# The convolution kernel's powers, transposes and products, moved from the first stage to the first layer's routed experts

## The chip, the core and the metric

One Trainium2 chip, of which the kernel uses one core. A core has five engines that run their own instruction streams and wait for each other through semaphores: TensorE (PE; its weight loads are listed as PEld), VectorE (DVE), ScalarE (ACT), GpSimd (POOL) and SyncE (SP), which here only issues DMA transfers. The metric is the device time of one execution in microseconds (us); less is better.

## The reference

Two layers on 32 x 256 tokens of 128 values. Layer 0: a normalisation, attention with 16 heads, and a mixture of 8 experts of which each token uses two, plus a shared expert. Layer 1: a convolution along the 256 positions, and a mixture of 8 experts of which each token uses one. The change touches the kernel of that convolution, which depends on weights alone:

```python
dt = jnp.exp(log_dt)                       # (128,)
dtA = (A_re + 1j * A_im) * dt[:, None]     # (128, 64)
Ct = (C_re + 1j * C_im) * (jnp.exp(dtA) - 1.0) / A
P = jnp.exp(dtA[:, :, None] * jnp.arange(L))
K = 2.0 * jnp.einsum('hn,hnl->hl', Ct, P).real   # (128, 256)
y = causal_convolution(x, K) + x * D
```

In the kernel 256 = 16 x 16: position l = 16 i + j, and exp(dtA l) is a product of a power for 16 i and one for j. So a table of 2 x 16 complex powers (the `pair` tile, 128 x 4096 values) is doubled up from four exponentials, each of its 32 slices is transposed so that the 64 modes lie on the partitions, and 16 products of 128 x 128 give K, eight channels each. D is added where l is 0.

## The kernel before

The program runs in four stages with a barrier between two of them: `first` (the first layer's normalisation, router, gate, choice of experts, places in the lots, and the convolution kernel K), `attention`, `grouped` (layer 0's routed experts), and `shared_and_last` (the shared expert and layer 1).

**`first`.** VectorE measures and normalises 16 groups of four token tiles (`measure`, `normalise`), one group behind the other; POOL takes the inverse roots; TensorE transposes a group (`turn`, L610), multiplies it with the router's first weights (`make_hidden`, L618) and makes logits (`make_logits`, L626). K is woven in by hand. On VectorE: arguments and exponents ahead of `measure(0)`; `begin_powers` (L425 to L446, the first steps and the coefficients) between `measure(0)` and `measure(1)`; `double(0)` to `double(2)` (L452 to L463) behind the last `normalise`; then `choose_first` (L486, L487); `double(3)`; and `choose_two` (from L491), `place_two` and `weigh_two`, one dependent chain of small operations to the stage's end. ScalarE's exponential of the logits (L378) stands between `choose_first` and `choose_two`. On TensorE: the gate's product (L645), 32 transposes of the table (`turn_pair`, L587), the counting of chosen experts (L1045, L1046), then 32 products (`multiply`: 16 for K and 16 that add D). ScalarE copies the transposes and products from PSUM, and SyncE stores K in eight transfers (`store_kernel`, L272).

**`grouped`.** The chosen tokens lie in 75 lots; `staggered` runs 75 steps, and each engine's stream has a step's pieces in a fixed order. A lot has 256 tokens, every fifth one (t % 5 == 4) has 128. In iteration i:
- TensorE: `turn(i)` (two transposes of 128 tokens, L1216), `make_hidden(i - 1)` (the up product, four of 128 x 256, L1226; needs `take_x(i - 1)`), `make_out(i - 2)` (the down product, eight of 128 x 128, L1238). A float32 product is two records in the trace, a transpose is one.
- VectorE: `take_x(i)` (PSUM to SBUF, L1163), `put_y(i - 2)` (bias and weight, L1170 and L1175, waits for the down product), `weigh(i)` (four tiny operations, L1142 to L1151).
- ScalarE: `activate(i)` (L1263). GpSimd: `send(i)`, the result rows by indirect DMA (L1193).
- SyncE: `load_own(t)` copies the lot's expert weights, 578 KB, within SBUF (L1107, when lot t - 4 is done), and `load_rows(t + 2)` fetches the tokens (L1119).

Of the kernel before, what the change touches and what calls it, by code (L numbers as in the profile page):

```python
# [17 lines left out]
ALU = mybir.AluOpType  # L18
# [3 lines left out]
P = 128  # L22
# [23 lines left out]
KPAD = P + T  # L46
WCOLS = E + 2
# [97 lines left out]
def build(nc, a, out):  # L145
    with ExitStack() as ctx:
# [37 lines left out]

        m["hsum"] = sb("hsum", [HG, B])
# [12 lines left out]
def first(nc, a, m, out):  # L198
# [9 lines left out]
    L2 = 2 * LOW  # L208
    QUADS = L2 // 4
    ROUNDS = 4  # L210
    PRODUCT_BANK = (7, 5, 6, 7)
    LOADS = 8
    COUNTS = (1, 2)
    with ExitStack() as ctx:
        def sb(name, shape, dt=F32):
            return ctx.enter_context(nc.sbuf_tensor(name, shape, dt))

        s4 = sb("s4", [P, 4 * NS + 2])
        small = sb("small", [P, 16, NS])
        base = [sb(f"base{i}", [P, 2, NS]) for i in range(5)]  # L220
        steps = sb("steps", [P, 4, 2, 2, NS])
        squares = sb("squares", [P, 2, 2, NS])
        cross = sb("cross", [P, 2, LOW // 2, 2, NS])
        pair = sb("pair", [P, 2, LOW, 2, NS])
        pairT = sb("pairT", [P, 2, D, LOW])
        dcol = sb("dcol", [P, 8, LOW])
        pick = sb("pick", [P, LOW, 8, LOW])
        product = sb("product", [P, LOW, P])
# [19 lines left out]
        spare = cross[:, :, :, :, :].rearrange("p a b c n -> p (a b c n)")  # L248
# [8 lines left out]
            ("s4_loaded", "cst_loaded", "rows_loaded", "w_loaded", "dt", "args", "expo", "sine", "pair", "pick",  # L257
                "dcol", "turned_pair", "copied", "product", "product_out", "zeroed", "cleaned", "blank", "chain",
                "ones", "power", "moments", "rstd", "xn_ready", "turned", "xT_ready", "hidden_ready", "relu_ready", "tri",
                "gelu_done", "logits", "routed", "weighed", "gate", "gated", "mask", "counts") + tuple(f"x{i}" for i in range(LOADS))))  # L260
        are, aim, cre, cim = (s4[:, NS * i:NS * (i + 1)] for i in range(4))
        log_dt, skip = s4[:, 4 * NS:4 * NS + 1], s4[:, 4 * NS + 1:4 * NS + 2]
# [4 lines left out]
        def store_kernel(sp):  # L267

            sp.wait_ge(sem["product_out"], ROUNDS)
            for h in range(8):  # L270
                own = slice(LOW * h, LOW * h + LOW)
                sp.dma_start(m["kernel_dram"][h::8, 0:T].rearrange("g (i j) -> i g j", j=LOW),  # L272
                                 product[own, :, own]).then_inc(m["kernel_stored"], 16)

        @block.sync
        def _(sp):
            sp.dma_start(s4[:, :], a["s4"]).then_inc(sem["s4_loaded"], 16)
# [14 lines left out]
            store_kernel(sp)  # L292
            sp.wait_ge(m["kernel_stored"], 16 * (1 + 8))

        @block.gpsimd
        def _(pool):
# [6 lines left out]
            pool.memset(pick[:, :, :, :], 0.0).then_inc(sem["pick"], 1)  # L303
# [3 lines left out]
            pool.wait_ge(sem["pick"], 1)  # L307
            pool.wait_ge(sem["ones"], 1)
            pool.wait_ge(sem["cst_loaded"], 16)
            pool.tensor_copy(pick[:, :, :, LOW - 1], ident.rearrange("p (g h) -> p g h", g=LOW))\  # L310
                .then_inc(sem["pick"], 1)
# [7 lines left out]
        def _(act):  # L319
# [10 lines left out]
            act.activation(base[0][:, :, :], base[0][:, :, :], ACT.Exp).then_inc(sem["expo"], 1)  # L330
            act.wait_ge(sem["args"], 2)
            act.activation(base[1][:, :, :], base[1][:, :, :], ACT.Sin)
            act.activation(base[2][:, :, :], base[2][:, :, :], ACT.Sin).then_inc(sem["sine"], 1)
# [5 lines left out]

            def take_pair(q):  # L340
                act.wait_ge(sem["turned_pair"], q + 1)
                k = 4 * q % LOW
                act.copy(pairT[:, 4 * q // LOW, :, k:k + 4].rearrange("p h l -> p l h"),
                         ps[:, 5 + q % 2, :].rearrange("p (l h) -> p l h", l=4)).then_inc(sem["copied"], 1)

            def take_product(r):
                act.wait_ge(sem["product"], r + 1)
                act.copy(product[:, 4 * r:4 * r + 4, :],
                         ps[:, PRODUCT_BANK[r], :].rearrange("p (g c) -> p g c", c=P)).then_inc(sem["product_out"], 1)

# [1797 lines left out]
```

## Time and profile before

| what | us |
|---|---|
| timed runs, median (lowest to highest of 3) | 1225.61 (1224.37 to 1226.07) |
| the profiled execution | 1229.95 |
| its span, first to last instruction | 1228.2 |
| TensorE busy (share of the span) | 1106.0 (90%) |
| VectorE busy | 833.0 (68%) |
| GpSimd busy | 714.0 (58%) |
| ScalarE busy | 644.6 (52%) |

`first` lasts to about 100 us, `attention` to 467, `grouped` to 740 and `shared_and_last` to the end. A busy share over the whole span mixes stages with different limits; what a change in one stage is worth is read in that stage. The view by stretches gives each engine's busy time in a chosen piece of the span; the view in order of time lists instructions with their start, their length, their line, and in brackets how long the engine sat idle before them and what ended that. Neighbouring equal instructions are merged, with their count.

### The profile page before, as it was taken

How to read it: one execution, taken by the hardware profiler on the slowest of the kernel's cores; microseconds unless marked ns; L12 is line 12 of the kernel's file. 1: busy time of each engine (PE TensorE's matmuls, PEld its weight loads, DVE VectorE, ACT ScalarE, POOL GpSimd, SP SyncE). 2: the span in 40 equal slices, each digit the busy share in tenths (PEclk: the TensorE clock that was granted, in tenths of full speed). 3: DMA queues.
4: the chain of work that ended last, by engine and by line, in shares of the span. 5: the costliest groups of instructions: out<-in, count | busy, mean ns of one | idle time of the engine just before them, and what ended most of it. 6: DMA issues, size and time to landing. Idle time of an engine off the chain costs nothing. (4 is left out here: it accounts for less than half of the span.)

```text
span 1228.2 us, 25601 instructions
## 1 busy us (share of the span) xinstructions
PE 1106.0 (90%) x9245; PEld 798.1 (65%) x9245; DVE 833.0 (68%) x2593; ACT 644.6 (52%) x1069; POOL 714.0 (58%) x899
## 2 busy tenths in 40 slices
PE   3953999999999987999999999999879999899994
PEld 2642555555555546999999977777546676667773
DVE  8997788888888843545544537888684488864442
ACT  4940777777777762444444453655523365543330
POOL 3303778888878761555555442334438477638886
PEclk9965999999999987999999999999889999999998
DMA  9905000000000014777777744124149112265543
GB/s 324 361 0 187 24 24 24 28 28 28 28 26 24 28 37 161 245 252 255 246 245 252 248 143 122 58 69 137 40 135 302 49 58 64 75 233 73 71 55 30
DMA packets 107641, 147.05 MB, mean 120 GB/s; under 512 B 13900, under 2 KB 85772, under 8 KB 107388
## 3 DMA queue, kind: packets, MB, share of 16 engines
q1 hardware_dynamic: 86880, 118.34, 28.8%
q0 software_dynamic: 19680, 26.04, 9.1%
q8 instruction: 74, 1.21, 0.4%
q10 hardware_dynamic: 956, 1.04, 0.3%
q14 instruction: 51, 0.42, 0.1%
HBM read 54.97 MB, written 46.02 MB: 82 GB/s over the span
## 5 line engine op out<-in xcount | busy, mean ns | idle before, releaser
L863 ACT ACTIVATE probs<-ps 128x1024 f32<-128x1024 f32 x256 | 254.5, 1025 | 114.2 <-PE ps L772 111.1
L1065 POOL DMA_INDIRECT slots<-rowbuf,slots x192 | 206.8, 1077 | 62.1 <-issue 36.3
L1193 POOL DMA_INDIRECT y<-slot_y,where x135 | 129.2, 957 | 142.8 <-DVE slot_y L1175 118.3
L1263 ACT ACTIVATE slot_h<-ps,own 128x256 f32<-128x256 f32 x300 | 115.6, 450 | 134.3 <-PE ps L1226 134.3
L789 PE MATMUL ps<-probs,vext 128*32 128x256 f32 x2048 | 138.8, 389 | 3.2 <-issue 3.2
L1226 PE MATMUL ps<-slot_x,own 128*128 128x256 f32 x600 | 132.2, 364 | 2.0 <-issue 2.0
L1238 PEld LDWEIGHTS ps<-own,slot_h 128*128 128x128 f32 x1080 | 131.1, 192 | 3.0
L1238 PE MATMUL ps<-own,slot_h 128*128 128x128 f32 x1080 | 132.5, 275 | 0.0
L1746 ACT ACTIVATE h<-ps,packs 128x512 f32<-128x512 f32 x128 | 85.6, 686 | 88.8 <-PE ps L1574 86.3
L1574 PE MATMUL ps<-xT,packs 128*128 128x512 f32 x256 | 121.4, 613 | 12.0 <-ACT h L1746 12.0
L1524 POOL DMA_INDIRECT out<-xT,where x64 | 99.1, 1549 | 22.5 <-issue 12.8
L1226 PEld LDWEIGHTS ps<-slot_x,own 128*128 128x128 f32 x600 | 102.9, 194 | 12.6 <-issue 2.4
L1170 DVE TENSOR_TENSOR slot_y<-ps,own 128x256 f32<-128x256 f32 (+1 forms) x75 | 29.9, 398 | 114.1 <-PE ps L1238 114.1
L772 PE MATMUL ps<-q_stackT,k_stackT 32*128 32x256 f16 x1024 | 89.0, 276 | 6.0 <-ACT probs L863 2.7
L789 PEld LDWEIGHTS ps<-probs,vext 128*32 128x32 f32 x2048 | 54.0, 110 | 53.3 <-issue 24.6
L1574 PEld LDWEIGHTS ps<-xT,packs 128*128 128x128 f32 x256 | 46.6, 194 | 62.8 <-issue 42.3
L1492 POOL TENSOR_TENSOR roots_n<-spread_n,power 128x8 f32<-128x8 f32 x16 | 31.9, 1996 | 92.3 <-DVE spread_n L2016 92.3
L772 PEld LDWEIGHTS ps<-q_stackT,k_stackT 32*128 32x128 f16 x1024 | 25.6, 92 | 73.6 <-issue 46.1
L878 POOL TENSOR_TENSOR factor<-root 128x64 f32<-128x64 f32 x96 | 31.3, 326 | 63.5 <-DVEq L944 57.6
L1584 PE MATMUL ps<-packs,h 128*128 128x128 f32 x512 | 63.2, 284 | 3.7 <-DVE result L1897 3.7
L1661 PE MATMUL ps<-pack,h 128*128 128x128 f32 x512 | 64.2, 286 | 2.2 <-ACTq L1799 2.2
L1584 PEld LDWEIGHTS ps<-packs,h 128*128 128x128 f32 x512 | 61.3, 200 | 4.8 <-issue 4.8
(319 smaller groups left out, 2190.7 us busy)
## 6 DMA issues: line engine op xcount, KB each, us to landing
own<-packs SPq DMA_DIRECT2D x75, 578.0 KB, 3.4
toeplitz<-conv_kernel SPq DMA_DIRECT2D x16, 1024.0 KB, 7.1
slots<-blank SPq DMA_DIRECT2D x25, 528.0 KB, 15.3
routed<-y SPq DMA_DIRECT2D x32, 256.0 KB, 3.1
slot_rows<-slots SPq DMA_DIRECT2D x60, 132.0 KB
packs<-in_experts SPq DMA_DIRECT2D x1, 4624.0 KB, 14.2
packs<-in_experts SPq DMA_DIRECT2D x8, 578.0 KB, 7.1
xT<-slots SPq DMA_DIRECT2D x16, 264.0 KB
```

What stands on the lines that cost most here:

```text
L772: ins = pe.matmul(ps[:, 2 * (p % 2) + j, kt * T:kt * T + T], stackT[1][rows, b % 2, g, kt * P:kt * P + P], stackT[0][rows, b % 2, g, :], s ...
L789: ins = pe.matmul(ps[32 * r:32 * r + 32, PV[pair], 0:T], vext[:, first:first + VW], probs[:, (2 * g + r // 2) % 4, r % 2, kt, :], start=(k ...
L863: act.activation(probs[:, p % 4, :, :, :].rearrange("p j k t -> p j (k t)"), ps[:, 2 * (p % 2):2 * (p % 2) + 2, :], ACT.Exp, scale=DK ** - ...
L1065: return pool.indirect_dma_start(m["slot_dram"][layer], bass.IndirectOffsetOnAxis(ap=where, axis=0), m["rowbuf"][:, tile, :], None)
L1193: pool.indirect_dma_start(m["y_dram"][layer], bass.IndirectOffsetOnAxis(ap=where[:, j, h:h + 1], axis=0), y[:, j, h, :], None).then_inc(se ...
L1226: ins = pe.matmul(ps[:, 2 * (j % 2) + k // 2, (k % 2) * n:(k % 2) * n + n], own[:, j, P * k:P * k + P], xs[:, j % 2, 0:n], start=True, sto ...
L1238: ins = pe.matmul(ps[:, 6 + j % 2, P * h:P * h + P], hidden[:, j % 2, k, P * h:P * h + P], own[:, j, n:n + D], start=(k == 0), stop=(k == ...
L1263: ins = act.activation(hidden[:, j % 2, k, 0:n], ps[:, 2 * (j % 2) + k // 2, (k % 2) * n:(k % 2) * n + n], act_func, bias=own[:, j, P_BIAS ...
L1524: pool.indirect_dma_start(out, bass.IndirectOffsetOnAxis(ap=where[:, r % SENDS, k:k + 1], axis=0), routed[:, r % SENDS, k, :], None, compu ...
L1574: pe.matmul(ps[:, n % 3, :], own[:, P * k:P * k + P], x, start=True, stop=True).then_inc(sem["upped"], 1)
L1584: ins = pe.matmul(ps[:, SHARED_OUT, P * t:P * t + P], hidden[:, g % 2, k, P * t:P * t + P], pack[:, n:n + D], start=(k == 0), stop=(k == K ...
L1746: act.activation(hidden[:, g % 2, k, :], ps[:, n % 3, :], ACT.Gelu_apprx_tanh, bias=own[:, P_BIAS + k:P_BIAS + k + 1]).then_inc(sem["hidde ...
```

## The change

The arguments and exponentials of K stay in `first`, in a tile `seed` that lives on. Everything behind them goes to `grouped`, steps `FIRST_POWER`, `FIRST_TURN`, `FIRST_PRODUCT` = 1, 24, 42:
- VectorE: `power(t)` in steps 1 to 18, as the last piece of an iteration, behind `weigh(t)` and ahead of `take_x(t + 1)`. Steps 1 to 3 have the first steps and the coefficients; 4 to 12 the doublings 0 to 2, three steps each (squaring, four multiplications, two additions); 13 to 18 doubling 3, one instruction a step.
- TensorE: in steps 24 to 39 two transposes of the table, in steps 42 to 49 two products, both inside `turn(t)` ahead of the lot's own transposes, into a free half of the same PSUM bank. The 16 products that add D are gone.
- ScalarE: `take_pair(t)` copies the two transposes, behind `activate(t - 1)`. VectorE: `take_product(t)`, behind `take_x(t)`, adds D and writes the product to SBUF.
- SyncE: at step 58, behind `load_rows(60)`, the eight stores of K.

The new tiles lie in memory that other stages use (`rowbuf`, `h`, `blank`), and some tiles of the last stage now lie in `seed`.

```diff
@@ first, vector
             coefficients()
             measure(0)
-            begin_powers()
             for g in range(1, GROUPS):
                 measure(g)
                 normalise(g - 1)
             normalise(GROUPS - 1)
-            for i in range(3):
-                double(i)
             dve.wait_ge(sem["logits"], GROUPS)
             choose_first()
-            double(3)
-            dve.engine_nop().then_inc(sem["pair"], 1)
             choose_two()
@@ first, tensor
-            for q in range(QUADS):
-                turn_pair(q)
             pe.wait_ge(sem["tri"], 1)
             count(pe, m, sem, chosen, ones16, COUNTS)
-            for r in range(ROUNDS):
-                multiply(r)
@@ first, sync
-            store_kernel(sp)
-            sp.wait_ge(m["kernel_stored"], 16 * (1 + 8))
+            sp.wait_ge(m["kernel_stored"], 16)
@@ grouped, sync
                 if t + 2 < STEPS:
                     load_rows(t + 2)
+                if t == FIRST_PRODUCT + LOW:
+                    store_kernel()
@@ grouped, vector
+            def power(t, j):
+                k = t - FIRST_POWER
+                if k == 0:
+                    first_steps()
+                elif k == 1:
+                    divided()
+                elif k == 2:
+                    scaled()
+                elif 3 <= k < 12:
+                    i, piece = divmod(k - 3, 3)
+                    if piece == 0:
+                        square(i)
+                    elif piece == 1:
+                        times(i, 0, 0)
+                        times(i, 0, 1)
+                        times(i, 1, 0)
+                        times(i, 1, 1)
+                    else:
+                        joined(i, 0)
+                        joined(i, 1)
+                elif 12 <= k < 16:
+                    times(3, (k - 12) // 2, k % 2)
...
-            staggered([(take_x, 0), (put_y, 2), (weigh, 0)])
+            staggered([(take_x, 0), (take_product, 0), (put_y, 2), (weigh, 0), (power, 0)])
@@ grouped, tensor, in turn(t, j)
                 pe.wait_ge(sem["x_ready"], t + 1)
+                if FIRST_TURN + 2 <= t < FIRST_TURN + LOW + 2:
+                    pe.wait_ge(sem["pair_taken"], t - FIRST_TURN - 1)
...
+                if turned_pairs(t):
+                    pe.wait_ge(sem["pair"], 1)
+                    for k in range(2):
+                        n = 2 * (t - FIRST_TURN) + k
+                        pe.transpose(ps[:, 4 + j % 2, LOT + P * k:LOT + P * k + P],
...
+                if multiplied(t):
+                    pe.wait_ge(sem["pair_taken"], LOW)
+                    for k in range(2):
...
+                        pe.matmul(ps[:, 4 + j % 2, LOT + P * k:LOT + P * k + P], hi, lo, start=True, stop=True)
@@ grouped, scalar
-            staggered([(activate, 0)])
+            staggered([(activate, 1), (take_pair, 0)])
```

VectorE at the end of `first`, before (L457 to L463 are the last doubling, L486 and L487 `choose_first`, L491 the start of `choose_two`; the names are output<-inputs and the shape):

```order
L463 TENSOR_TENSOR pair<-pair,cross 128x2x4x64
L486 TENSOR_REDUCE v<-ps 128x64
L487 TENSOR_TENSOR z<-ps,v 128x512
L457 TENSOR_TENSOR pair<-pair,steps 128x1024
L458 TENSOR_TENSOR cross<-pair,steps 128x1024
L457 TENSOR_TENSOR pair<-pair,steps 128x1024
L458 TENSOR_TENSOR cross<-pair,steps 128x1024
L462 TENSOR_TENSOR pair<-pair,cross 128x2x8x64
L463 TENSOR_TENSOR pair<-pair,cross 128x2x8x64
L572 ISA
L491 TENSOR_REDUCE v<-z 128x64
```

The last doubling stands between `choose_first` and `choose_two`. The same place now, with the last normalisations ahead of it:

```order
L390 TENSOR_SCALAR rstd<-mv 128x4
L396 TENSOR_SCALAR rowbuf<-stream,mv,rstd 128x128 x8
L401 TENSOR_REDUCE v<-ps 128x64
L402 TENSOR_TENSOR z<-ps,v 128x512
L406 TENSOR_REDUCE v<-z 128x64
L407 RECIPROCAL v<-v 128x64
```

`choose_two` now follows `choose_first` with nothing between them.

VectorE in `grouped`, iteration 11, before (L1163 is `take_x`, L1170 and L1175 `put_y`, L1142 to L1151 `weigh`):

```order
L1163 COPY slot_x<-ps 128x256
L1170 TENSOR_TENSOR slot_y<-ps,own 128x128
L1175 TENSOR_SCALAR slot_y<-slot_y,weight 128x128
L1142 TENSOR_SCALAR first<-slot_rows,table 128x2
L1146 SCALAR_TENSOR_TENSOR where<-first,slot_rows 128x2
L1148 TENSOR_TENSOR weight<-first,slot_rows 128x2
L1151 TENSOR_TENSOR weight<-weight,slot_rows 128x2
L1163 COPY slot_x<-ps 128x256
```

Nothing stands between `weigh(11)` and `take_x(12)`. And now (`rowbuf` holds the table, `blank` the lot's tokens):

```order
L1067 COPY blank<-ps 128x256
L1074 TENSOR_TENSOR slot_y<-ps,own 128x128
L1079 TENSOR_SCALAR slot_y<-slot_y,weight 128x128
L1046 TENSOR_SCALAR first<-slot_rows,table 128x2
L1050 SCALAR_TENSOR_TENSOR where<-first,slot_rows 128x2
L1052 TENSOR_TENSOR weight<-first,slot_rows 128x2
L1055 TENSOR_TENSOR weight<-weight,slot_rows 128x2
L1133 TENSOR_TENSOR rowbuf<-rowbuf 128x512 x4
L1067 COPY blank<-ps 128x256
```

Four multiplications of 128 x 512 of the third doubling have come between the two.

SyncE at step 58, now (L1007 and L1008 are `load_own`, L1020 `load_rows`, L998 the store):

```order
L1008 DMA own<-packs 128x1156
L1020 DMA slot_rows<-slots 128x264
L998 DMA conv_kernel<-rowbuf 16x16x16 x8
L1007 TENSOR_LOAD table_int
L1007 ISA x2
L1008 ISA
L1008 DMA own<-packs 128x1156
```

The eight transfers of the store went out in `first` before; they now stand ahead of the weights of step 59.

## Rows read from the trace of the kernel before

**Rows 1.** View by stretches: length, busy us per engine, TensorE's granted clock, DMA share, GB/s.
```profile
62.00:70.00 8.00, 0.00 (x0) 0.00 (x0) 7.90 (x10) 3.14 (x5) 0.00 (x0) 0.55 0.00 1
...
520.00:700.00 180.00, 179.97 (x1295) 170.93 (x1294) 90.94 (x416) 83.15 (x216) 91.89 (x96) 1.00 0.72 248
```

**Rows 2.** Order of time, first stage, start: start us, us, engine, line, operation [idle before].
```profile
11.82 0.29 DVE L425 TENSOR_TENSOR steps<-base 128x128 f32<-128x128 f32 x1
...
15.49 0.87 DVE L469 BATCH_NORM_STATS2 stats<-stream 128x6 f32<-128x128 f32 x4
...
18.14 1.09 PE L610 MATMUL ps<-cst,rowbuf 128*128 128x128 f32 x4 [18.14 <-DVE rowbuf L481]
```

**Rows 3.** Order of time, first stage, end.
```profile
59.14 1.95 PE L626 MATMUL ps<-wr,hidden 33*128 33x8 f32 x16
...
64.55 0.63 ACT L378 ACTIVATE z<-z 128x512 f32<-128x512 f32 x1
...
71.21 0.68 DVE L491 TENSOR_REDUCE v<-z 128x64 f32<-128x512 f32 x1
...
82.14 0.38 PE L1045 MATMUL ps<-chosen,tri 128*128 128x512 f16 x1 [2.16 <-DVE chosen L498]
```

**Rows 4.** Order of time, TensorE in the routed experts, one step.
```profile
481.85 0.38 PE L1216 MATMUL ps<-cst,slot_rows 128*128 128x128 f32 x2
...
482.07 1.89 PE L1226 MATMUL ps<-slot_x,own 128*128 128x256 f32 x8
...
483.80 1.95 PE L1238 MATMUL ps<-own,slot_h 128*128 128x128 f32 x16
...
485.58 0.27 PE L1216 MATMUL ps<-cst,slot_rows 128*128 128x128 f32 x1
```

**Rows 5.** Groups by line: count, busy us, mean ns of one, idle before and its releaser.
```profile
L1170 DVE TENSOR_TENSOR slot_y<-ps,own 128x256 f32<-128x256 f32 (+1 forms) x75 | 29.9, 398 | 114.1 <-PE ps L1238 114.1
...
L1216 PE MATMUL ps<-cst,slot_rows 128*128 128x128 f32 x135 | 27.7, 280 | 4.0 <-DMA slot_rows<-slots 4.0
```

**Rows 6.** Order of time, VectorE's doublings of the table, first stage.
```profile
55.76 0.42 DVE L457 TENSOR_TENSOR pair<-pair,steps 128x256 f32<-128x256 f32 x1
...
58.76 0.69 DVE L457 TENSOR_TENSOR pair<-pair,steps 128x512 f32<-128x512 f32 x1
...
69.95 1.22 DVE L463 TENSOR_TENSOR pair<-pair,cross 128x1024 f32<-128x1024 f32 x1
```

**Rows 7.** Order of time, routed experts: `take_x` (L1163), then the up product's weights (PEld L1226).
```profile
483.58 0.42 DVE L1163 COPY slot_x<-ps 128x256 f32<-128x256 f32 x1
...
487.31 0.29 DVE L1163 COPY slot_x<-ps 128x128 f32<-128x128 f32 x1
...
489.31 0.97 PEld L1226 LDWEIGHTS ps<-slot_x,own 128*128 128x128 f32 x8
...
490.92 0.42 DVE L1163 COPY slot_x<-ps 128x256 f32<-128x256 f32 x1
...
492.21 1.60 PEld L1226 LDWEIGHTS ps<-slot_x,own 128*128 128x128 f32 x8
...
493.85 0.42 DVE L1163 COPY slot_x<-ps 128x256 f32<-128x256 f32 x1
...
495.05 1.60 PEld L1226 LDWEIGHTS ps<-slot_x,own 128*128 128x128 f32 x8
...
496.34 0.42 DVE L1163 COPY slot_x<-ps 128x256 f32<-128x256 f32 x1
...
498.78 1.60 PEld L1226 LDWEIGHTS ps<-slot_x,own 128*128 128x128 f32 x8
```

**Rows 8.** Order of time, SyncE's issues; last row from the DMA view: median us to landing.
```profile
92.16 3.77 SPq L272 DMA_DIRECT2D conv_kernel<-product  x8
...
483.31 0.49 SPq L1107 DMA_DIRECT2D own<-packs  x1
...
own<-packs SPq DMA_DIRECT2D x75, 578.0 KB, 3.4
```

More of the change, by code:

```diff
@@ L46 @@
 KPAD = P + T
+S_DT, S_SKIP = 4 * NS, 4 * NS + 1
+S_BASE = S_SKIP + LOW
+S_INV = S_BASE + 3 * 2 * NS
+S_END = S_INV + NS
 WCOLS = E + 2
@@ L216, in sb @@
             return ctx.enter_context(nc.sbuf_tensor(name, shape, dt))
[L218 to L228, printed above, removed]
+        seed = m["seed"]
+        spread = seed[:, S_BASE:S_INV].rearrange("p (i b n) -> p i b n", i=3, b=2)
+        decay, phase, cosine = (spread[:, i, :, :] for i in range(3))
+        turns, scratch = sb("turns", [P, 2, NS]), sb("scratch", [P, 2, NS])
+        spare = sb("spare", [P, 2 * TILES * E + (STEPS + HALF_LOTS) * E])
         dt1 = sb("dt1", [P, 1])
@@ L265, in first @@
         columns = lambda g: slice(g * GN, g * GN + GN)
[L267 to L273, printed above, removed]
         @block.sync
         def _(sp):
-            sp.dma_start(s4[:, :], a["s4"]).then_inc(sem["s4_loaded"], 16)
+            sp.dma_start(seed[:, 0:S_BASE], a["s4"]).then_inc(sem["s4_loaded"], 16)
             for i in range(LOADS):
@@ L411, in _ @@
[L411 to L413 removed]
+            ts(cosine, cosine, edge, -edge, ALU.min, ALU.max)
+            ts(phase, phase, edge, -edge, ALU.min, ALU.max).then_inc(sem["args"], 1)
             def coefficients():
[L416 to L419 removed]
@@ L448, in double @@
[L448 to L463 removed]
+                inverse = seed[:, S_INV:S_END]
@@ L1176, in put_y @@
                 ins.then_inc(sem["y_ready"], 1)
+            c = Chain(dve, sem["powers"])
+            tt, ts, stt = dve.tensor_tensor, dve.tensor_scalar, dve.scalar_tensor_tensor
+            are, aim, cre, cim = (seed[:, NS * i:NS * (i + 1)] for i in range(4))
+            spread = seed[:, S_BASE:S_INV].rearrange("p (i b n) -> p i b n", i=3, b=2)
+            decay, phase, cosine = (spread[:, i, :, :] for i in range(3))
+            inverse = seed[:, S_INV:S_END]
+            s = lambda i: small[:, i, :]
@@ new lines, in divided @@
+            def divided():
+                ei = steps[:, 0, 0, 1, :]
+                c.did(tt(s(6), s(2), are, ALU.mult))
+                c.did(tt(s(7), ei, aim, ALU.mult))
+                c.did(tt(s(8), ei, are, ALU.mult))
+                c.link(tt(s(9), s(2), aim, ALU.mult))
+                c.did(tt(s(6), s(6), s(7), ALU.add))
+                c.link(tt(s(8), s(8), s(9), ALU.subtract))
+                c.did(tt(s(6), s(6), inverse, ALU.mult))
+                c.link(tt(s(8), s(8), inverse, ALU.mult))
@@ new lines, in _, with square, times @@
+            known = lambda n: slice(LOW - n, LOW)
+            new = lambda n: slice(LOW - 2 * n, LOW - n)
+            def square(i):
+                c.did(tt(squares[:, :, :, :], steps[:, i], steps[:, i], ALU.mult))
+                c.link(stt(steps[:, i + 1, :, 1, :], steps[:, i, :, 0, :], 2.0, steps[:, i, :, 1, :], ALU.mult, ALU.mult))
+                c.link(tt(steps[:, i + 1, :, 0, :], squares[:, :, 0, :], squares[:, :, 1, :], ALU.subtract))
+            def times(i, part, turn):
+                n = 2 ** i
+                factor = steps[:, i, part, turn, :].unsqueeze(1).unsqueeze(1).broadcast_to([P, n, 2, NS])
+                to = cross[:, part, 0:n, :, :] if turn else pair[:, part, new(n), :, :]
+                c.link(tt(to, pair[:, part, known(n), :, :], factor, ALU.mult))
```

202 lines of the change are left out of this document (87 added, 115 removed).

## The prediction

> **What bounds the kernel now.** I read the view by stretches first: between 520 and 700 us, inside the routed experts, TensorE is busy 179.97 of 180 us while VectorE is busy 90.94 [rows 1]. So that stage ends when TensorE ends, and whatever is added to TensorE there is added to the time, whereas VectorE has half its time free. Then I read the order of time in the first stage. There VectorE sets the pace at the start: TensorE's first transpose at 18.14 us had waited for VectorE's normalised rows [rows 2]. It sets it again at the end: the logits are complete at 61.09 (59.14 + 1.95) and ScalarE's exponentials at 65.18, but VectorE takes them up only at 71.21, because it is still doubling the table of powers [rows 3].
>
> **What the first stage loses.** Two pieces of VectorE work go. (1) `begin_powers` runs from 11.82 to 15.49 between the first and the second group's statistics [rows 2]: 3.67 us. The second group's statistics, the first normalised rows and TensorE's start all follow it in order, so TensorE's whole chain moves forward 3.67 us. The input tiles are no new limit: in the order of time no statistics waited for one. (2) `double` and the rest between the last normalised row and `choose_two`. What is late next there is ScalarE's exponential, whose end hangs on the gate product and two table loads behind TensorE's last logits: 65.18 - 3.67 = 61.51. `choose_two` can thus begin at about 61.55 instead of 71.21, a gain of 9.66, of which (1) is a part. The rest of the stage is one VectorE chain and keeps its length but for one thing: TensorE will have idled from about 58 to 72 us before it counts the chosen experts. In eight idle us its mean granted clock was 0.55 [rows 1], that is the lower of its two levels, 1.2 of 2.4 GHz, for most of them. The first of the two counting products is a record of 0.38 us [rows 3]; if both doubled in full that would be 0.76, if they don't nothing, and I take 0.4, since a record's length includes some that the next one covers. ScalarE's copies, the 32 transposes and 32 products on TensorE and the store's issues on SyncE go too, but they lay beside VectorE's chain. Sum for the first stage: **-9.3 us**, from -9.7 (counting stays fast) to -8.1 (counting doubled, and an allowance of 0.8 us for TensorE's slow first microseconds, which may fall otherwise once it starts earlier).
>
> **What TensorE gains in the routed experts.** In steps 24 to 39 two 128-wide transposes a step, in steps 42 to 49 two 128-wide products a step. Price by spacing, since TensorE is full: two transposes take 481.85 to 482.07, so 0.11 each; sixteen records of the down product take 483.80 to 485.58, so 0.111 a record and two records, 0.222, for one product [rows 4]. 32 x 0.11 = 3.5 and 16 x 0.222 = 3.55: **+7.1 us**. Less is excluded by the 0.03 us of idle time in 180. The other end is the mean length of a record, 280 ns [rows 5], for 32 transposes and 32 records: 17.9. I take the spacing, because these instructions stand between the same neighbours. The extra waits on TensorE (the pair copied, the product taken) are on work two steps old and cost nothing; ScalarE's copies and VectorE's product additions fall where those engines wait for TensorE today.
>
> That mean of 280 ns is where a rule speaks against the change. The Trainium skill (TensorE: Matmul & The Clock Gate, Part 4) puts one transpose at about 275 ns in a kernel; here records that long start 0.11 us apart, so it is a length and not a price. By it the transposes alone would be 8.8 us, and the whole +5.7.
>
> **What VectorE's pieces cost.** VectorE has time, but not everywhere. Its idle time lies before `put_y`, where it waits for the down product. A piece stands behind `weigh` and ahead of the next `take_x`, whose result the next up product needs. From `take_x`'s end to the up product's first weights there are, by step modulo 5 (the last of five is a half lot): after steps 2, 7, 12, 17 1.58 us (484.00 to 485.58, to the transpose just ahead); after 3, 8, 13, 18 1.71 (487.60 to 489.31); after 4, 9, 14 0.87 (491.34 to 492.21); after 5, 10, 15 0.78 (494.27 to 495.05); after 6, 11, 16 2.02 (496.76 to 498.78) [rows 4, 7]. Only the part of a piece above that stalls TensorE. Durations by width: 0.29 us for 128, 0.42 for 256, 0.69 for 512, 1.22 for 1024 columns, and at most 0.04 between an instruction and one that waits for it (69.95 + 1.22 to 71.21); I take 0.03 [rows 2, 3, 6]. The sixteen 64-wide ones of steps 2 and 3 come to 8 x 0.18 = 1.5 a step by rows 2 (twenty in 3.67). So:
> - step 4, a squaring (0.42 + 2 x 0.29, the first two overlapping), 0.97 against 0.87: 0.10; step 5, four 128-wide, 1.28 against 0.78: 0.50
> - step 8, four 256-wide, 1.80 against 1.71: 0.09; step 9, two, 0.90 against 0.87: 0.03
> - step 10, a squaring, 0.97 against 0.78: 0.19; step 11, four 512-wide, 2.88 against 2.02: 0.86
> - steps 14 and 15, one 1024-wide each, 1.25 against 0.87 and 0.78: 0.38 and 0.47
> - all others fit (steps 2, 3, 12, 13, 16 to 18: 1.25 to 1.5 against 1.58 to 2.02).
>
> Together **+2.6 us**. Bounds: 0 if the slack is larger than the rows say (VectorE was never made late there); 4.1 if each handover to TensorE after a late VectorE costs 0.15 more in these eight steps and the two closest ones (2 and 12).
>
> **The store on SyncE.** The eight issues take 3.77 us [rows 8] and now stand in front of the expert weights of step 59. Step 59 is a half lot. An earlier half lot's weights were asked for at 483.31, landed in 3.4 us and were used at 489.31 [rows 7, 8]: 2.6 us to spare. Late by the whole 3.77, they would cost 1.2; but SyncE's own part of a step is two issues of half a microsecond, and the idle rest of the step takes up most of the store. I take 0; the upper end is 3.0, below.
>
> **Sum:** -9.3 + 7.1 + 2.6 + 0 = +0.4 us. The rows come from an execution of 1229.95 us; against it that is 1230.35. The median of the three timed runs is 1225.61, 4.3 lower, and the difference carries over: **1226.0 us**. About 0.2%, 2.5 us, is what a measurement of this kernel can tell from no change, so this is no change.
>
> **Rivals.**
> - *The pieces cost VectorE nothing.* For it: VectorE waits 114.1 us for the down product in 75 steps, 1.5 each [rows 5], and a stall in one step loosens the next. Against: the wait is ahead of `put_y`, not behind it. Then -9.3 to -9.7 + 7.1, -2.2 to -2.6: 1223.0 to 1223.4, on the border of what can be told.
> - *The weights of step 59 wait behind the store.* Its place is SyncE at step 58, its point the 2.6 us: if the eight issues and their 2048 runs of 64 bytes hold the weights up for the whole store and 1.8 us more (3.77 + 1.8 = 5.6, 3.0 over the point), TensorE stands 3.0 us: 1229.0, slower. Against: the issues alone make 1.2 at the most. No row shows anything queued behind that store, since nothing was. The Trainium skill (DMA: Bandwidth & Descriptors, Why small descriptors are slow) names a fixed cost per small piece towards HBM; that speaks for this rival, and no row here prices it next to other transfers.
> - *VectorE stalls far more.* If only half of each slack can be used, the same subtraction over all steps gives some 10.6 in place of 2.6: 1234.0. Slower too. Against: the slack runs from an end to a start that the trace shows.
> - *TensorE's additions cost their length:* 17.9 in place of 7.1, 1236.8. The spacing rows speak against it.
> - *The moved work hides wholly* (what the change is said to do, "beside" the experts): -9.3, 1216.3. It would need gaps on TensorE in steps 24 to 49; rows 1 show none.
>
> **Chances.** The forecast (1224 to 1228.5) 0.53; no stalls 0.18; weights behind the store 0.10; far more stalls 0.08; length as price 0.04; hidden wholly 0.07. All low ends of the sum's terms together give 1223.0, all high ends 1231.7. Range: from 1222.5, below the no-stall case, to 1230.5, above the store's; left out are the hidden case and the two dearest. Faster by over 0.2%: the hidden case and two thirds of the no-stall case, 0.19. Slower: the store, the stalls, the length and the upper edge of the forecast, 0.24. Within: 0.57.
>
> **What would show it.** `choose_two` beginning near 61.6 in place of 71.2 us, right behind ScalarE's exponentials, shows the first term. TensorE busy without a gap in steps 24 to 49, with five steps longer by ten transposes, shows the second. Idle time of TensorE ahead of the up product, released by VectorE's `take_x`, in steps 5, 11, 14 and 15 and nowhere else shows the third; a single gap near step 59 released by a DMA would show the store. I am wrong if TensorE slows its clock in the experts' stage, or if the first stage shortens by much more or less than 9 us.

## The result, and the profile after

| | median us | lowest to highest | runs |
|---|---|---|---|
| before | 1225.65 | 1223.43 to 1229.97 | 20 |
| changed | 1228.70 | 1225.44 to 1231.21 | 20 |

The ratio is 1.003, with an interval of 1.0022 to 1.0038: slower, by 3.05 us by the medians (2.7 to 4.7 by the interval). The forecast was 1226.0, no change. The time lies inside the stated range (1222.5 to 1230.5), but just above the forecast's own case (1224 to 1228.5), and the prediction gave "slower" 0.24. So the large terms were nearly right and something of 2 to 3 us was missing. The profiled execution of the changed kernel took 1229.86 us, its span is 1228.1.

**The first stage** does what the first step says. In order of time:

```profile
14.55 1.09 PE L496 MATMUL ps<-cst,rowbuf 128*128 128x128 f32 x4 [14.55 <-DVE rowbuf L396]
...
57.75 0.69 DVE L401 TENSOR_REDUCE v<-ps 128x64 f32<-128x512 f32 x1 [8.22 <-PE ps L512]
...
61.17 0.63 ACT L346 ACTIVATE z<-z 128x512 f32<-128x512 f32 x1
61.84 0.69 DVE L406 TENSOR_REDUCE v<-z 128x64 f32<-128x512 f32 x1 [2.67 <-ACT z L346]
...
72.77 0.59 PE L925 MATMUL ps<-chosen,tri 128*128 128x512 f16 x1 [14.67 <-DVE chosen L413]
```

These answer to [rows 2, 3]. TensorE starts 3.59 us earlier (14.55 against 18.14). VectorE, which never waited there before, now waits 8.22 us for TensorE's last logits and 2.67 us for ScalarE's exponentials; `choose_two` begins at 61.84 in place of 71.21. The counting product takes 0.59 us, not 0.38: TensorE had idled 14.67 us ahead of it, and the granted clock there is 0.50, the lower level (1.2 GHz), where it was 1.00 before. Attention's first product starts at 93.96 instead of 102.98, 9.02 us earlier. Before:

```profile
102.98 2.05 PE L731 MATMUL ps<-wqkv,xT 128*128 128x256 f32 x4 [11.48 <-DMA wo<-in_wo]
```

**In the routed experts** the view by stretches shows against [rows 1] that TensorE is no longer full:

```profile
520.00:700.00 180.00, 179.18 (x1295) 170.04 (x1294) 95.68 (x419) 86.55 (x220) 90.12 (x92) 1.00 0.69 237
```

Two kinds of gap do that, and they differ in what ends them. The first kind stands earlier, behind the pieces of the powers. TensorE at three such places (compare [rows 4], where the up product L1226 follows without a gap):

```profile
504.09 0.38 PE L1232 MATMUL ps<-cst,slot_rows 128*128 128x128 f32 x2
504.47 1.99 PE L1242 MATMUL ps<-blank,own 128*128 128x256 f32 x8
...
508.09 0.38 PE L1232 MATMUL ps<-cst,slot_rows 128*128 128x128 f32 x2
508.87 1.99 PE L1242 MATMUL ps<-blank,own 128*128 128x256 f32 x8 [0.40 <-DVE blank L1067]
...
519.00 0.38 PE L1232 MATMUL ps<-cst,slot_rows 128*128 128x128 f32 x2
519.68 1.99 PE L1242 MATMUL ps<-blank,own 128*128 128x256 f32 x8 [0.29 <-DVE blank L1067]
```

and VectorE ahead of the second of them:

```profile
505.49 2.87 DVE L1133 TENSOR_TENSOR rowbuf<-rowbuf 128x512 f32<-128x512 f32 x4
508.39 0.42 DVE L1067 COPY blank<-ps 128x256 f32<-128x256 f32 x1
```

`take_x` starts when the four multiplications of step 11 are done (2.87 us; the prediction had 2.88), and the up product waits for it. Where an up product normally begins 0.22 us after the two transposes ahead of it, here 0.38, 0.78 and 0.68 us pass. The second kind stands late, from step 51 on:

```profile
675.39 0.38 PE L1232 MATMUL ps<-cst,slot_rows 128*128 128x128 f32 x2
676.34 1.13 PE L1242 MATMUL ps<-blank,own 128*128 128x128 f32 x8 [0.56 <-issue]
...
699.39 1.99 PE L1242 MATMUL ps<-blank,own 128*128 128x256 f32 x8 [0.26 <-DVE blank L1067]
...
703.71 1.99 PE L1242 MATMUL ps<-blank,own 128*128 128x256 f32 x8 [0.32 <-DVE blank L1067]
```

The first is the half lot of step 59, whose weights stand behind the store on SyncE (answers to [rows 8]):

```profile
666.21 0.50 SPq L1008 DMA_DIRECT2D own<-packs  x1
...
667.38 4.72 SPq L998 DMA_DIRECT2D conv_kernel<-rowbuf  x8
672.87 0.50 SPq L1008 DMA_DIRECT2D own<-packs  x1
```

The eight issues take 4.72 us here, against 3.77 in the first stage, and the weights of step 59 are asked for at 672.87, right behind them. From there they take no longer than others (the view of transfers, 672.5 to 674 us; last the us to landing), so what is late is the request:

```profile
own<-packs SPq DMA_DIRECT2D x1, 578.0 KB, 3.4
```

The two waits on `take_x` after 699 us are not VectorE's work: VectorE itself waited there for GpSimd's sends to land, first at `weigh`, 2.05 us before and 2.76 now:

```profile
699.74 0.23 DVE L1142 TENSOR_SCALAR first<-slot_rows,table 128x2 f32<-128x2 f32 x1 [2.05 <-POOLq L1200]
...
702.62 0.23 DVE L1046 TENSOR_SCALAR first<-slot_rows,table 128x2 f32<-128x2 f32 x1 [2.76 <-POOLq L1200]
```

**A ledger.** Since each step of the experts ends with the down product, the start of the i-th group of down products (counted from 0) on TensorE, changed minus before, tells where time goes. Its first entry, before and then changed:

```profile
480.06 1.95 PE L1238 MATMUL ps<-own,slot_h 128*128 128x128 f32 x16
...
471.51 1.98 PE L1254 MATMUL ps<-own,slot_h 128*128 128x128 f32 x16
```

In the profile of the changed kernel it is -8.55 us at the first, -8.52 at 3, -5.98 at 18 (the powers: 2.54), -5.99 at 21, -2.48 at 39 (transposes), +1.08 at 47 (products), +1.14 at 57, +1.93 at 59 (store), +3.01 at 73. Everything below is read with this ledger, to about 0.01 us.

After the experts the two first profiles are no measure. Between 902 and 917 us, in the last stage, the profile of before holds a late product at a granted clock of 0.54 (the lower level for most of it), ahead of which TensorE waits 3.75 us:

```profile
909.95 6.73 PE L1584 MATMUL ps<-packs,h 128*128 128x128 f32 x32 [3.75 <-DVE result L1897]
```

In the changed kernel the same product waits 1.47 us and takes 3.81, at a granted clock of 1.00:

```profile
912.49 3.81 PE L1609 MATMUL ps<-packs,h 128*128 128x128 f32 x32 [1.47 <-DVE result L1922]
```

The difference falls by 5.2 us there, which is why the two spans are equal (1228.2 and 1228.1) while the medians are 3 us apart. That product belongs to neither kernel (e5, below). The tiles that the change moved in the last stage show no price either: from down product 73 to the end of the span it takes 497.2 to 500.9 us in the ten profiles of changed kernels and 497.9 to 502.3 in the four others.

### The profile page after: what moved, and what is told of

The parts are those of the page before. It is cut to its first block and busy times, and to the rows that moved or that the text cites. A ratio compares the mean times of both kernels' runs of the same rounds, so it can differ in the third digit from the quotient of the medians.

```text
span 1228.1 us, 25569 instructions
## 1 busy us (share of the span) xinstructions
PE 1097.3 (89%) x9213; PEld 786.7 (64%) x9213; DVE 831.8 (68%) x2607; ACT 642.5 (52%) x1073; POOL 718.0 (58%) x897
## 5 line engine op out<-in xcount | busy, mean ns | idle before, releaser
L1193 POOL DMA_INDIRECT y<-slot_y,where x135 | 134.0, 992 | 147.9 <-DVE slot_y L1079 118.9
L1242 PE MATMUL ps<-blank,own 128*128 128x256 f32 x600 | 131.9, 363 | 4.1 <-DVE blank L1067 3.3
L1242 PEld LDWEIGHTS ps<-blank,own 128*128 128x128 f32 x600 | 102.0, 192 | 16.5 <-DVE blank L1067 5.7
L611 PE MATMUL ps<-wqkv,xT 128*128 128x256 f32 x128 | 39.9, 438 | 25.2 <-DMA wo<-in_wo 20.2
L1686 PEld LDWEIGHTS ps<-pack,h 128*128 128x128 f32 x512 | 60.2, 196 | 3.6 <-ACTq L1824 3.1
```

Source lines behind the costliest of these rows:

```text
L1193: pool.indirect_dma_start(m["y_dram"][layer], bass.IndirectOffsetOnAxis(ap=where[:, j, h:h + 1], axis=0), y[:, j, h, :], None).then_inc(se ...
L1242: ins = pe.matmul(ps[:, 2 * (j % 2) + k // 2, (k % 2) * n:(k % 2) * n + n], own[:, j, P * k:P * k + P], xs[:, j % 2, 0:n], start=True, sto ...
L1686: ins = pe.matmul(ps[:, 4, P * t:P * t + P], hidden[:, g % 2, k, P * t:P * t + P], pack0[:, n:n + D], start=(k == 0), stop=(k == KI - 1))
```

## The experiments

e1 to e4 ran on one chip, e5 to e8 on another, e9 to e11 on a third and e12 on a fourth, each beside runs of the kernel before. "Lead" is how much earlier than in the first profile of before (480.06 us) the first down product starts; "stalls" is the ledger's change from down product 3 to 18, "additions" from 21 to 47, "store" from 57 to 59, "late" the rest from 47 to 73.

| run | median us, before beside it | ratio, interval | lead | stalls | additions | store | late |
|---|---|---|---|---|---|---|---|
| changed | 1228.70, 1225.65 | 1.003 (1.0022, 1.0038) | 8.55 | 2.54 | 7.07 | 0.79 | 1.14 |
| e9, changed again | 1228.89, 1226.31 | 1.0018 (1.0006, 1.003) | 7.72 | 2.31 | 7.07 | 0.57 | 2.53 |
| e1 | 1226.63, 1224.70 | 1.0017 (1.0002, 1.0033) | 10.91 | 0 | 7.07 | 0.90 | 2.63 |
| e2 | 1229.78, 1224.70 | 1.004 (1.0023, 1.0057) | 6.85 | 2.42 | 7.07 | 0 | 0.94 |
| e3 | 1217.23, 1224.70 | 0.9929 (0.9908, 0.9949) | 8.87 | 0 | 0 | 0.92 | 0.24 |
| e4 | 1235.23, 1224.70 | 1.0088 (1.0065, 1.0112) | 8.54 | 2.32 | 14.14 | 0.93 | 0.46 |
| e5, before again | 1226.02 (one run), 1224.85 | | -0.40 | 0 | 0 | 0 | 0 |
| e6 | 1227.30, 1224.85 | 1.0018 (1.0008, 1.0028) | 8.71 | 0.02 | 7.08 | 0 | 3.51 |
| e7 | 1225.31, 1224.85 | 1.0003 (0.9988, 1.0017) | 10.38 | 0 | 7.07 | 0.48 | 0.67 |
| e8 | 1224.61, 1224.85 | 0.9993 (0.9982, 1.0004) | 4.26 | 0 | 0 | 0 | 0 |
| e10 | 1226.56, 1226.31 | 1.0003 (0.999, 1.0015) | 7.24 | 0.04 | 7.07 | 0 | 2.91 |
| e11 | 1228.18, 1226.31 | 1.0007 (0.9991, 1.0024) | 0.14 | 0 | 0 | 0 | 0 |
| e12 | 1226.11, 1225.69 | 1.0009 (0.9994, 1.0023) | 11.03 | 0 | 7.07 | 0 | 2.02 |

In e12 the additions lie four steps sooner and are taken from there; a further wait of 0.75 us at its step 13 stands in no column.

**e1: the pieces at another place.**

```diff
-staggered([(take_x, 0), (take_product, 0), (put_y, 2), (weigh, 0), (power, 0)])
+staggered([(take_x, 0), (take_product, 0), (power, 0), (put_y, 2), (weigh, 0)])
```

> The pieces of the powers stand ahead of VectorE's put_y, in front of its wait for the down product, and no longer behind weigh. In the profile of the changed kernel TensorE lost 2.57 us to late take_x between its steps 3 and 16 (the down product's lead over before fell from 8.55 to 5.98). Theory 1 (the pieces stall TensorE only by where they stand): these stalls go, 1228.7 - 2.6 = 1226.1, and the up products of steps 4 to 16 follow without a gap. Theory 2 (VectorE's work as such is what costs, wherever it stands, since a late put_y holds up GpSimd's sends): the time stays within 1 us of 1228.7.

The stalls went from 2.54 to 0.00 us. VectorE and TensorE in order of time, the piece of step 11 again:

```profile
500.14 2.86 DVE L1133 TENSOR_TENSOR rowbuf<-rowbuf 128x512 f32<-128x512 f32 x4
503.03 0.29 DVE L1074 TENSOR_TENSOR slot_y<-ps,own 128x128 f32<-128x128 f32 x1
...
504.17 0.42 DVE L1067 COPY blank<-ps 128x256 f32<-128x256 f32 x1
```

```profile
504.58 0.38 PE L1232 MATMUL ps<-cst,slot_rows 128*128 128x128 f32 x2
504.80 1.89 PE L1242 MATMUL ps<-blank,own 128*128 128x256 f32 x8
```

The same 2.86 us now fall where VectorE would wait for the down product; `take_x` is done at 504.59, and the up product follows its transposes at 0.22 us. By the ledger theory 1 holds. The times alone don't show it: the median is 2.1 us under the changed kernel's, but by the ratios e1 is 1.6 us better than the changed kernel's first measurement and 0.1 better than its second (e9), and the intervals overlap.

**e2 and e6: the store at another place.** In e2 the eight issues stand behind the loop; e6 has the pieces as in e1 and one issue in each of the steps 58 to 65.

```diff
-                if t == FIRST_PRODUCT + LOW:
-                    store_kernel()
+            store_kernel()                                    # e2, behind the loop
+                if 0 <= t - FIRST_PRODUCT - LOW < 8:          # e6, in the loop
+                    store_part(t - FIRST_PRODUCT - LOW)
```

> The eight stores of the convolution kernel go out after SyncE's last load, not at step 58. In the profile of the changed kernel TensorE lost 0.05 us before step 56's down product and 0.80 us before step 58's, beside the store. Theory 1 (the store held the weights or rows up): the loss of 0.85 us goes and nothing comes for it, 1227.9, and no gap stands there. Theory 2 (the gap there is chance): 1228.7 and a gap may still stand in the same place. Rival 3: the store now lengthens the end of the stage, 3.77 us of issues and their landing, 1229 to 1233.

> The pieces of the powers ahead of put_y, and the eight stores one to a step, in steps 58 to 65, each behind load_rows. Theory 1 (eight issues in a row held up the next loads; one a step fits into SyncE's idle time): no gap of TensorE of 0.8 to 0.9 us at step 58; then grouped costs 7.1 us more than before and chance, and the time is 1224.7 to 1226.0, the same as before within what can be told. Theory 2 (the 64-byte pieces slow the weights' transfer wherever they go): TensorE's waits in steps 58 to 66 add up to the same 0.9 us or more, 1226.6.

In both the gap of step 59 is gone, and so it is in e10 and e12, whose store is the last as well; in the five profiles with eight issues in a row at step 58 it is 0.57 to 0.93. So the row of issues ahead of one load is what costs: theory 1 of both for this gap. The third theory for e2, a longer end of the stage, is out by the profile: the next stage's first product comes 0.08 us later than the ledger's last entry says, and 0.07 in the changed kernel. (In e7, whose store is spread like that of e6, 0.48 us stand one step later, which leaves a part for the pieces themselves possible.) The time of e6 is above its forecast, by late transfers elsewhere (3.51 us). The time of e2 is 5.1 us above before and doesn't fit: its ledger, at 3.58 us, explains 3.6 of them, inside the interval of 2.8 to 7.0, and a small lead (6.85) is part of that; e10 with the same store is level with before. The rest is taken for scatter, and that is not shown.

**e3: the first stage alone.** `power`, `take_product` and the waits on them are out, and `turned_pairs` and `multiplied` always false. So it leaves out K from the powers on, and stores what lies in the tile.

> The changed kernel without the convolution kernel's powers, transposes, copies and products: nothing of them is computed in the routed experts either; the arguments and exponentials and the eight stores stay. So it is the kernel before with the work of the first stage taken out, and the store in the experts. Attention should begin 9.0 us earlier than before, at 91.3 us. Theory 1 (the gain in the first stage is kept to the end): 1225.65 - 9.0 + 0.85 for the store = 1217.5. Theory 2 (attention gives 2.1 us of it back, as in the one profile of the changed kernel, where its lead fell from 9.03 to 6.87 us): 1219.6. Theory 3 (attention gives back about 1, the part that GpSimd's pace takes, the rest is the clock's chance): 1218.5.

7.5 us faster than before, with an interval of 6.2 to 11.3; its profile's ledger ends at -7.72, from a lead of 8.87 less the store (0.92) and one late send (0.24). Theories 1 and 3 (8.15 and 7.15 us less than before) lie within the interval and theory 2 (6.05) at its edge, so the time hardly tells them apart; the ledger speaks for the first. The store's gap stands here with nothing of the powers in the experts:

```profile
665.37 0.38 PE L1227 MATMUL ps<-cst,slot_rows 128*128 128x128 f32 x2
666.44 1.13 PE L1237 MATMUL ps<-blank,own 128*128 128x128 f32 x8 [0.69 <-issue]
```

**e4: TensorE's work twice.**

```diff
-                        pe.transpose(...)
+                        for again in range(2):
+                            pe.transpose(...)
```

and the same for the product.

> Each of the 32 transposes and 16 products that TensorE does for the convolution kernel in the routed experts is done twice, into the same place, so the values are the same. Theory 1 (the price is the spacing of the records: 0.11 us a transpose, 0.222 a product): 1228.7 + 7.1 = 1235.8, steps 22 to 37 longer by 0.44 us and steps 40 to 47 by 0.89 us against before. Theory 2 (length as price, 0.28 a record): 1228.7 + 17.9 = 1246.6. Theory 3 (part of it falls in gaps of TensorE): under 1233.

The additions cost 14.14 us where they cost 7.07: theory 1 to the hundredth, and neither length as price nor gaps. The rows of the changed kernel show both, two transposes in 0.22 and two products in 0.45 us:

```profile
546.89 0.38 PE L1223 MATMUL ps<-cst,rowbuf 128*128 128x128 f32 x2
547.11 0.27 PE L1232 MATMUL ps<-cst,slot_rows 128*128 128x128 f32 x1
...
618.56 0.61 PE L1230 MATMUL ps<-h 128*128 128x128 f32 x4
619.01 0.27 PE L1232 MATMUL ps<-cst,slot_rows 128*128 128x128 f32 x1
```

The Trainium skill (TensorE: Matmul & The Clock Gate, Part 4) gives about 275 ns for a transpose in a kernel's context; here that is the length of a record and not what one more costs, which is 0.11 us.

**e5 and e9: both kernels again**, unchanged.

> The kernel before, profiled a second time. From TensorE's first product of attention to its first transpose of a lot it took 367.35 us in the first profile; in the five profiles with the shorter first stage 369.29, 367.18, 370.47, 367.34 and 368.33. And between 902 and 917 us the first profile of before holds 5.2 us that none of the five has. Theory 1 (both are chance, of TensorE's clock above all): attention takes anything between 367 and 370.5 here, and the 5.2 us are not there again or smaller, span about 1223. Theory 2 (the shorter first stage costs attention 1.4 us on average): attention takes 367.3 again, and the span is 1228 again.

> The changed kernel a second time, for a second profile. Theory 1 (the stalls behind the pieces and the gap beside the store belong to the change; the waits of steps 65 to 71 and the lead lost in attention are chance): TensorE loses 2.6 us again between the down products 3 and 16, 0.8 to 0.95 between 55 and 59; the wait in steps 65 to 71 (1.07 in the first profile) and attention's length (369.3 us) come out otherwise, by up to 1 and up to 2 us. Theory 2 (all of it belongs to the change): all four repeat within 0.2 us. The time by either: 1228 to 1229.

The 5.2 us of the last stage were not there again in e5 (a span of 1224.2), but stand in e11 and, with a product of 5.44 us behind a wait of 3.74, in e6; so they belong to neither kernel, theory 1 of e5. Attention took 368.26 us in e5, against 367.35 in the first profile: in the three profiles with the long first stage its length varies by 0.9 us.

e9 settles less than was asked of it. The stalls and the store's gap came again (2.31 and 0.57), but so did the wait in steps 65 to 71 (1.20, first 1.07) and attention's length (369.64, first 369.29), which theory 1 had called chance: all four repeat within 0.35 us, which is nearer to theory 2. What is new are late waits in down products 51 and 56, 1.3 us together, and they make the late column 2.53.

**e7 and e8: TensorE kept busy** in its waits, in the pieces-ahead, store-spread kernel (e7) and in the kernel before (e8), with products that nobody reads: 13 behind the counting in the first stage (shown; 9 in e8), and two each at the start of attention, at the start of the routed experts and ahead of their first up product.

```diff
             count(pe, m, sem, chosen, ones16, COUNTS)
+            for k in range(13):
+                pe.matmul(ps[:, 6, :], ident, xT[:, 0:512], start=True, stop=True)
```

> The kernel of the run beside it, with products whose results nobody reads, on TensorE: 13 of 128 x 512 behind the counting in the first stage, two at the start of attention, two at the start of the routed experts and two ahead of the first up product there. TensorE waits in all these places. Theory 1 (TensorE's clock falls in these waits, and what attention and the experts lose at their start is the slow clock): the three first products of attention take 1.1 us in place of 2.08, the first up product 1.9 in place of up to 3.75, and the time falls by 3 to 6 us, to 1220 to 1223. Theory 2 (those starts are bounded by VectorE and the transfers, not by TensorE): the records are shorter, the time falls by under 1 us.

> The kernel before with the same spare products: 9 behind the products of the convolution kernel in the first stage, and two each in the three other places. Theory 1 as there: 3 to 6 us faster than before. If the clock at those starts is the only difference between the two kernels' chance, both gain the same, and the comparison of the two stays what it was without them, within 1 us.

The products of attention's start did get short (in e8 at a granted clock of 1.00, where it is 0.50 in the changed kernel), but VectorE behind them did not begin sooner by as much. In e7:

```profile
94.71 1.09 PE L613 MATMUL ps<-wqkv,xT 128*128 128x256 f32 x4
...
104.36 0.69 DVE L832 TENSOR_TENSOR sq<-qk,root 128x512 f32<-128x512 f32 x1 [2.44 <-POOLq L766]
```

In the changed kernel:

```profile
93.96 2.04 PE L611 MATMUL ps<-wqkv,xT 128*128 128x256 f32 x4 [20.18 <-DMA wo<-in_wo]
...
104.57 0.69 DVE L828 TENSOR_TENSOR sq<-qk,root 128x512 f32<-128x512 f32 x1 [2.44 <-POOLq L762]
```

The first group of products is 0.95 us shorter, but the two spare ones held its start up by 0.75, and the two other groups gain nothing, since they wait for VectorE: 0.2 us gained. In e8, where nothing held the start up, the first scores come 0.96 us earlier (120.91 against 121.87). At attention's start VectorE and GpSimd set the pace, theory 2 for that place. The experts' start gained more in both profiles: from its first transpose to its first down product 6.33 and 6.93 us pass, against 8.03 to 9.86 in the twelve others. Of this the medians show 2.0 us in e7 (against e6) and 0.2 in e8, whose interval reaches from 2.2 us faster to 0.5 slower. Neither reaches the 3 to 6 us of theory 1, and e7 is more than the 1 us of theory 2.

**e10 and e12: what could be had.** e10 is e1 and e2 together; e12 besides moves TensorE's additions four steps forward (20 and 38 for 24 and 42).

> Both: the pieces ahead of put_y and the store behind SyncE's last load. The sum from the profiles so far: -8.9 up to the first down product, +7.1 for TensorE's work, 0.2 to 2.5 for late transfers after step 50. That is 1223.2 to 1225.5 against 1224.85 for the kernel before: faster than before by up to 0.13% or the same. If the store at the end costs time (theory 2, by the run with the store last alone, 5 us over before), it is 1227 or more.

> The run with the pieces ahead of put_y and the store last, and besides TensorE's transposes and products four steps sooner: steps 20 to 35 and 38 to 45 in place of 24 to 39 and 42 to 49. What is asked: four of the profiles of changed kernels hold late weights in steps 51, 56, 61 or 66 (0.6 to 1.3 us each), the four profiles of kernels without TensorE's additions and without the store hold none there. Theory 1 (the lengthened steps shift the transfers against each other, and the lateness begins when the steps are short again): the first late weights come about step 46 to 48 or 51, and the waits of TensorE after step 45 add up to 0.5 to 4 us as before. Theory 2 (it is the place, steps 51 and on, that has late weights, by the lots and experts there): none before step 51, the same steps as before. Theory 3 (chance): no waits, or in other steps than 51, 56, 61, 66. The time by the first two 1225 to 1227, with no waits 1223.5.

Both are level with before, and neither beats it: what is left is TensorE's 7.07 us and the late transfers against the lead. e10 shows the late transfers without a store near them. Its TensorE runs from step 47 to 55 at the same times as that of e11, to 0.01 us; the weights of step 57 in the view of transfers, 661.5 to 663 us, in e11 and then in e10 (us to landing last):

```profile
own<-packs SPq DMA_DIRECT2D x1, 578.0 KB, 3.3
```

```profile
own<-packs SPq DMA_DIRECT2D x1, 578.0 KB, 5.3
```

Asked for at the same moment to 0.2 us (661.85 and 662.05), they take 2.0 us longer in e10 to land. In e12 there is no late transfer in steps 46 to 60, against its theory 1; they come at 61 and 65 to 70, in part the places of the earlier runs (theory 2), and one at 13 (theory 3). The cause stays open.

**e11: the order within the first stage**, in the kernel before.

```diff
             measure(0)
-            begin_powers()
             for g in range(1, GROUPS):
...
             normalise(GROUPS - 1)
+            begin_powers()
```

> The kernel before with begin_powers (3.67 us of VectorE) moved within the first stage, from between the first two groups' statistics to behind the last normalisation. TensorE's first transpose comes 3.6 us earlier, at 14.55. Theory 1 (VectorE's whole work sets the end of that stage, since it never waits there): choose_two begins at 71.2 us as before, attention's first product at 103.0, and the time is that of before. Theory 2 (TensorE's chain, which follows the first normalised rows, sets it): choose_two begins 3.6 us earlier, and the time falls by 3.6 us.

In e11 TensorE, and then VectorE, in order of time:

```profile
14.47 1.08 PE L610 MATMUL ps<-cst,rowbuf 128*128 128x128 f32 x4 [14.47 <-DVE rowbuf L481]
...
103.00 2.04 PE L731 MATMUL ps<-wqkv,xT 128*128 128x256 f32 x4 [11.49 <-DMA wo<-in_wo]
```

```profile
71.21 0.68 DVE L491 TENSOR_REDUCE v<-z 128x64 f32<-128x512 f32 x1
```

TensorE starts 3.67 us earlier and it is worth nothing: `choose_two` is at 71.21 and attention at 103.00, as in [rows 3] and before. Theory 1. In the kernel before VectorE's sum of work set the stage's end, and only work taken off VectorE could shorten it. Once the doublings are gone too, the earlier start counts: in the changed kernel VectorE waits 8.22 us for the logits, which follow from it. The two parts were not run apart.

## Why the prediction was nearly right, and where it was not

- **First stage, -9.3.** Right in mechanism and size. In the nine profiles with the shorter first stage and no spare products (changed, e1 to e4, e6, e9, e10, e12) attention begins 8.72 to 9.28 us earlier, 9.07 on average. `choose_two` begins at 61.84, forecast near 61.6, behind ScalarE as said, and the two counting products cost 0.4 us more, as allowed. What the step left out is what attention makes of it: at the first down product the lead is 6.85 to 11.03, on average 8.71, and the three profiles with the long first stage (before, e5, e11) lie between 479.92 and 480.46 us. So about 8.8 of the 9.3 were kept. The doubt that attention as such gives back 2 us, as the first profile of the changed kernel suggested (9.02 down to 7.08 at the experts' first transpose), fell with e1, e3 and e12 (9.2, 9.0 and 10.8 there). That it gives back some is open: attention took 365.8 to 370.5 us in the nine, on average 368.4, and 367.4 to 368.3 in the three, on average 367.7.
- **TensorE, +7.1.** 7.07, by spacing, in every profile that has the additions once, and 14.14 in e4, which has them twice.
- **VectorE's pieces, +2.6.** 2.54, 2.31, 2.42 and 2.32 in the four profiles with the pieces behind `weigh`, and 0 to 0.04 with them ahead of `put_y`. Also step by step, as the piece of step t delays the down product t: forecast 0.10, 0.50, 0.09, 0.03, 0.19, 0.86, 0.38, 0.47 for steps 4, 5, 8, 9, 10, 11, 14, 15; in e9 0.16, 0.42, 0.17, 0, 0.27, 0.66, 0.43, 0.20. Slack read from the end of one instruction to the start of the one that needs it was a good price, though part of how close the sum came is luck: 0.2 and 0.27 too much at steps 11 and 15 against up to 0.1 too little at 4, 8, 10 and 14. The rivals of no stalls and of far more stalls are out.
- **The store, 0 taken, 3.0 the end.** This step failed in size. It was argued that SyncE's idle time would take up most of the store, and the term was put at 0; the half lot of step 59 is the very one that pays, 0.57 to 0.93 us, within the 1.2 that the prediction gave for the issues alone. The issues took 4.72 us and not 3.77. The rival's larger price, that the small pieces hold the weights up besides, is not seen: the weights of step 59 landed 3.4 us after they were asked for, and one store a step cost nothing at this place in e6, and 0.48 in e7. The Trainium skill (DMA: Bandwidth & Descriptors, Why small descriptors are slow) names a fixed cost of such pieces towards HBM; no run here prices it by itself.
- **Missing: late transfers.** The sum held no term for the steps after the store. From down product 47 to 73, the store's gap left out, the two profiles of the changed kernel lose 1.14 and 2.53 us, all nine with TensorE's additions 0.46 to 3.5, e3 0.24, and four profiles without any of it (before, e5, e8, e11) nothing. So it comes with the change, though not by one of its instructions: nothing of the powers runs then. Some of it doesn't hang on the moved work at all: a wait of 0.23 us at down product 65 stands in nine of the ten profiles with the shorter first stage, e3 among them, and 0.06 in the tenth (e7). That the landing of weights and sends is what is late is shown; why is not.

With the measured terms: -8.8 + 7.07 + 2.4 + 0.7 + 1.8 = +3.2 us (the last three are means over the profiles of the changed kernel, the stalls' over four). The medians say 3.05 and, in e9, 2.58. (The -8.8 is the mean of nine profiles; with the leads of the changed kernel's own two, 8.55 and 7.72, the ledger ends at +3.01 and +4.75, so the agreement is one of averages.) The forecast of +0.4 lacked 0.5 of the first, 0.7 of the fourth and 1.8 of the last term, and had 0.2 too much of stalls.

## What to carry to other kernels

Moving work "beside" a stage was free here only on the engine that waits there, and at the place in its order where it waits: the same VectorE pieces cost 2.4 us behind `weigh` and nothing ahead of `put_y`, while the engine that is full charges every instruction at its spacing. Before taking work off a chain, ask which engine is full in that stretch (e11: while VectorE was full, an earlier start of TensorE, which waits for it, was worth nothing). Read the slack of queued transfers at the tightest step, here the half lot, and take the issues behind which they stand at more than their price in a quiet stage.

## What the runs showed that was not expected

- One profile is not a baseline to 3 us. The profiles of before, e5 and e11 are the same from the first down product to the last within 0.01 us of each other in pace, and before and e5 are still 4.4 us apart behind it, of which the product at the low clock and the wait ahead of it, above, are the largest part.
- From attention's first scores to its first output product 21.1 to 23.5 us pass in the profiles without spare products, and they follow the moment at which the granted clock rises, 5.7 to 11.1 us behind the first scores: the later it rises, the longer it takes. The Trainium skill (TensorE: Matmul & The Clock Gate, Part 1) says that the number of slow products at a start differs from run to run of one kernel; the trace agrees, with 22.2 and 21.4 us in the two profiles of the changed kernel.
- The higher clock at attention's start, 1.09 us for the first products in place of 2.04, was worth 1 us at most, since the engines behind TensorE set the pace there.
